# Flamingo block on one core: the order of W1's loads, who splits W1, and who copies transposed probabilities for two sequences

### What does this kernel compute?

```python
x = x + tanh(g_xattn) * attention(layernorm(x), ctx, ctx)     # softmax(mask(q k^T)) v, then w_out
X = layernorm(x).reshape(-1, 512).astype(float16)
D = gelu(dot(X.astype(float32), W0.T) + bias0).astype(float16)   # 2048 wide
E = dot(D.astype(float32), W1.T) + bias1
x = x + tanh(g_ffn) * E.astype(float16)
```

### What does the change do?

The loads of W1 are put ahead of the first four fetches of W0 for group 1 in the DMA queue's order. GpSimd casts W1's chunks 0 to 7 and also splits chunks 6 and 7; ScalarE casts chunks 8 to 15, four of them behind the activations of places 52 to 55 and four between the exponentials of stage 7. VectorE splits 0 to 5 in stage 6 (it split 0 to 11 there), and 8 to 15 in stage 7 (it split 12 to 15 there). In stages 6 and 7, that is for sequences 5 and 6, ScalarE makes all four copies of the transposed probabilities; before, it made two and VectorE two. Semaphores are divided by engine to match.

```diff
@@ -52,9 +52,14 @@
 SPLIT_EARLY = 8
 W0_CASTS = {-1: range(0, 2), 0: range(2, 5), 1: range(5, 6), 2: range(6, 7), 3: range(7, 8)}
 W0_SUBS = {0: range(0, 5), 5: range(5, 8)}
-W1_CASTS = {5: range(0, 4), 6: range(4, 12), 7: range(12, 16)}
-W1_SUBS_BEHIND = {PLACES * 6 + 2: range(0, 2), PLACES * 6 + 3: range(2, 4), PLACES * 6 + 4: range(4, 6),
-                  PLACES * 6 + 5: range(6, 9), PLACES * 6 + 6: range(9, 12), PLACES * 7 + 1: range(12, 16)}
+
+
+W1_POOL = 8
+W1_CASTS = {5: range(0, 6), 6: range(6, W1_POOL)}
+W1_POOL_SUBS = range(6, W1_POOL)
+W1_ACT_CASTS = {PLACES * 6 + 4: (8,), PLACES * 6 + 5: (9,), PLACES * 6 + 6: (10,), PLACES * 6 + 7: (11,)}
+W1_SUBS_BEHIND = {PLACES * 6 + 2: (0, 1), PLACES * 6 + 3: (2,), PLACES * 6 + 4: (3,), PLACES * 6 + 5: (4,),
+                  PLACES * 6 + 6: (5,), PLACES * 7: (8, 9), PLACES * 7 + 1: range(10, 16)}
 
 
 def first_unit(place):
@@ -90,6 +95,11 @@
 def sums_apart(s):
 
     return (2, 3) if s < SEQS and first_unit(PLACES * s + 2) else ()
+
+
+def copied_by_act(s):
+
+    return (0, 1, 2, 3) if s < EARLY + 2 else (0, 2)
 
 
 def after(eng, semaphore, value):
@@ -220,7 +230,9 @@
         x_copied = sem("x_copied")
         w0_hi_done = sem("w0_hi_done")
         w0_split = sem("w0_split")
-        w1_hi_done = sem("w1_hi_done")
+        w1_hi_pool = sem("w1_hi_pool")
+        w1_hi_act = sem("w1_hi_act")
+        w1_split_pool = sem("w1_split_pool")
         w1_split = sem("w1_split")
         hidden_summed = sem("hidden_summed")
         hidden_rounded = sem("hidden_rounded")
@@ -301,12 +313,12 @@
                 load(f + 1)
                 store_w0(f)
             load(9)
-            for f in range(W0_RING):
-                fetch_w0(1, f)
             for c in range(FC):
                 if SPLIT_EARLY + c < FC:
                     store_w0(SPLIT_EARLY + c)
                 load_w1(c)
+            for f in range(W0_RING):
+                fetch_w0(1, f)
             for group in range(FFN_GROUPS):
                 if group:
                     for f in range(W0_RING, FC):
@@ -363,7 +375,11 @@
 
             def cast_w1(c):
                 pool.wait_ge(w1_landed[c], 16)
-                nc.gpsimd.tensor_copy(w_split[:, c, 0:D], w_raw[:, c, D:2 * D]).then_inc(w1_hi_done, 1)
+                nc.gpsimd.tensor_copy(w_split[:, c, 0:D], w_raw[:, c, D:2 * D]).then_inc(w1_hi_pool, 1)
+                if c in W1_POOL_SUBS:
+                    pool.wait_ge(w1_hi_pool, c + 1)
+                    nc.gpsimd.tensor_tensor(w_split[:, c, D:2 * D], w_raw[:, c, D:2 * D],
+                                            w_split[:, c, 0:D].bitcast(FP32), ALU.subtract).then_inc(w1_split_pool, 1)
 
             nc.gpsimd.memset(ident[:, :], 0.0).then_inc(const_zeroed, 1)
             nc.gpsimd.memset(ident16[:, :], 0.0).then_inc(const_zeroed, 1)
@@ -388,9 +404,6 @@
             for s in range(SEQS + 1):
                 if s + 1 < SEQS:
                     rope(s + 1)
-                if s > EARLY + 1:
-                    for c in W1_CASTS.get(s, ()):
-                        cast_w1(c)
                 if s < SEQS:
                     scale_probs(s, 0)
                     scale_probs(s, 1)
@@ -442,6 +455,10 @@
                 act.wait_ge(w0_raw_landed[f], 16)
                 nc.scalar.activation(w_split[:, f, 0:D], w_raw[:, f, D:2 * D], ACT.Copy)\
                     .then_inc(w0_hi_done, 1)
+
+            def cast_w1(c):
+                act.wait_ge(w1_landed[c], 16)
+                nc.scalar.activation(w_split[:, c, 0:D], w_raw[:, c, D:2 * D], ACT.Copy).then_inc(w1_hi_act, 1)
 
             def copy_x(j):
                 act.wait_ge(x_transposed, j + 1)
@@ -500,12 +517,19 @@
                 if s > EARLY:
                     if s < SEQS:
                         copy_queries(s)
-                    copy_probs(s - 1, 0)
-                    copy_probs(s - 1, 2)
+                    for g in copied_by_act(s - 1):
+                        copy_probs(s - 1, g)
                     activate(place)
                     if s < SEQS and first_unit(place):
                         load_table(ACT.Exp, 2 * s)
-                if s < SEQS:
+                if s == EARLY + 2:
+                    cast_w1(12)
+                    cast_w1(13)
+                    exponentials(s, (0, 1))
+                    cast_w1(14)
+                    cast_w1(15)
+                    exponentials(s, (2, 3))
+                elif s < SEQS:
                     exponentials(s, (0, 1, 2, 3))
                 if first_unit(place + 1):
                     load_table(ACT.Gelu, 2 * s + 1)
@@ -516,6 +540,8 @@
                     activate(place + p)
                     if s == EARLY:
                         cast_w0(SPLIT_EARLY + p)
+                    for c in W1_ACT_CASTS.get(place + p, ()):
+                        cast_w1(c)
                     for j, behind in x_transposes(s):
                         if p == behind:
                             copy_x(j)
@@ -637,7 +663,10 @@
                                         w_split[:, f, 0:D].bitcast(FP32), ALU.subtract).then_inc(w0_split, 1)
 
             def split_w1(c):
-                dve.wait_ge(w1_hi_done, c + 1)
+                if c < W1_POOL:
+                    dve.wait_ge(w1_hi_pool, c + 1)
+                else:
+                    dve.wait_ge(w1_hi_act, c - W1_POOL + 1)
                 nc.vector.tensor_tensor(w_split[:, c, D:2 * D], w_raw[:, c, D:2 * D],
                                         w_split[:, c, 0:D].bitcast(FP32), ALU.subtract).then_inc(w1_split, 1)
 
@@ -724,10 +753,13 @@
             for s in range(EARLY, SEQS + 1):
                 place = PLACES * s
                 if s > EARLY:
-                    copy_probs(s - 1, 1)
-                    copy_probs(s - 1, 3)
+                    for g in range(GROUPS):
+                        if g not in copied_by_act(s - 1):
+                            copy_probs(s - 1, g)
                     widen(place)
                 finish(place)
+                for c in W1_SUBS_BEHIND.get(place, ()):
+                    split_w1(c)
                 if s + 1 < SEQS:
                     normalise(s + 1)
                 if s < SEQS:
@@ -907,7 +939,10 @@
                     if t == 0:
                         pe.wait_ge(hidden_ready, FC * group + f + 1)
                         if group == 0:
-                            pe.wait_ge(w1_split, f + 1)
+                            if f in W1_POOL_SUBS:
+                                pe.wait_ge(w1_split_pool, f - W1_POOL_SUBS[0] + 1)
+                            else:
+                                pe.wait_ge(w1_split, f + 1 if f < W1_POOL else f + 1 - len(W1_POOL_SUBS))
                     for half in range(2):
                         last = nc.tensor.matmul(ps_ffn[t % 2][:, :], hidden[:, f, t * P:(t + 1) * P],
                                                 w_split[:, f, half * D:(half + 1) * D],
```

### What did one profiled run look like?

The page is one execution under the profiler, slowest core; times in us unless marked ns, Lnnn a source line. Parts: engine busy times, 40 slices in busy tenths (PEclk is TensorE's granted clock), DMA queues, the critical chain, the costliest instruction groups (busy, mean ns, idle before and its releaser), DMA issues.

```text
span 421.0 us, 7026 instructions
## 1 busy us (share of the span) xinstructions
PE 396.5 (94%) x2244; PEld 283.9 (67%) x2244; DVE 256.0 (61%) x959; ACT 215.6 (51%) x665; POOL 171.4 (41%) x178
## 2 busy tenths in 40 slices
PE   8389998999959999999999999999999999999995
PEld 3355556575745777768586777768686767888884
DVE  5898888998898475483947274583845232322121
ACT  2788887968535153574957162675856101333000
POOL 4668883734949345180817254170803100000000
PEclk9799999999997999999999999999999999999999
DMA  6994000499710120437380110246370000683001
GB/s 175 336 370 148 2 3 0 145 366 414 271 50 2 37 77 25 129 129 232 112 269 22 56 59 26 76 144 218 132 255 2 25 26 25 225 292 108 26 25 50
DMA packets 28212, 53.51 MB, mean 127 GB/s; under 512 B 3088, under 2 KB 13456, under 8 KB 28048
## 3 DMA queue, kind: packets, MB, share of 16 engines
q1 hardware_dynamic: 27456, 52.97, 37.3%
q10 hardware_dynamic: 720, 0.10, 0.1%
HBM read 40.48 MB, written 12.58 MB: 126 GB/s over the span
## 4 chain that ended last, share of the span: by engine, by line
PE 65%; ACT 11%; DVE 9%; POOL 8%; issue 5%; DMA 2%; SPq 0%; POOLq 0%; DVEq 0%; ACTq 0%
PE bank L912 29%; PE bank L895 21%; PE bank L858 6%; ACT probs L438 4%; PE bank L812 4%; ACT L468 2%; POOL probs_odd L361 2%; ACT probs L435 2%; PE bank L846 2%; PE bank L830 2%; DVE w_split L641 2%; DMA ctx_ring<-in_ctx 2%; POOL probs L361 2%; DVE probs L564 1%; ACT hidden L464 1%
## 5 line engine op out<-in xcount | busy, mean ns | idle before, releaser
L912 PE MATMUL bank<-w_split,hidden 128*128 128x512 f32 x512 | 130.1, 407 | 0.0
L912 PEld LDWEIGHTS bank<-w_split,hidden 128*128 128x128 f32 x512 | 95.2, 190 | 29.5 <-issue 8.7
L895 PE MATMUL bank<-x_t,w_ring 128*128 128x512 f32 x384 | 93.2, 398 | 0.3
L895 PEld LDWEIGHTS bank<-x_t,w_ring 128*128 128x128 f32 x384 | 71.1, 188 | 21.6 <-issue 5.3
L438 ACT ACTIVATE probs<-probs,minus_max 128x128 f32<-128x128 f32 x176 | 67.9, 388 | 21.0 <-DVE minus_max L564 21.0
L464 ACT ACTIVATE hidden<-bank,bias 128x512 f16<-128x512 f32 x64 | 43.9, 686 | 63.3 <-PE bank L895 58.5
L361 POOL TENSOR_TENSOR probs<-probs,inv_sum 128x512 f32<-128x512 f32 x54 | 61.5, 1159 | 29.8 <-DVE inv_sum L587 29.8
L858 PE MATMUL bank<-w_out,mixed_t 128*128 128x512 f32 x128 | 58.5, 599 | 4.3 <-DVE mixed_t L610 4.2
L656 DVE CAST hidden<-hidden 128x512 fp32r<-128x512 f16 x64 | 32.6, 516 | 49.0 <-ACT hidden L464 49.0
L349 POOL TENSOR_TENSOR qk_cos<-qk_normed,rope_cos 128x640 f32<-128x640 f32 x15 | 23.3, 1556 | 93.5 <-DVE qk_normed L553 93.5
L564 DVE CUSTOM_DVE_ANT_0 probs<-bank,causal 128x128 f32<-128x128 f32 x224 | 49.2, 285 | 9.5 <-PE bank L830 9.5
(11 more groups left out here) (74 smaller groups left out, 459.4 us busy)
## 6 DMA issues: line engine op xcount, KB each, us to landing
w_ring<-w_split_out SPq DMA_DIRECT2D x48, 512.0 KB, 4.2
w_raw<-in_w_t SPq DMA_DIRECT2D x32, 256.0 KB, 6.5
w_split_out<-w_split SPq DMA_DIRECT2D x16, 512.0 KB, 7.5
x_ring<-in_x SPq DMA_DIRECT2D x16, 256.0 KB, 3.4
out<-x_ring SPq DMA_DIRECT2D x16, 256.0 KB, 2.0
ctx_ring<-in_ctx SPq DMA_DIRECT2D x16, 64.0 KB, 3.4
w_out<-in_w_out_t SPq DMA_DIRECT2D x1, 1024.0 KB, 8.3
norm_w<-in_q_norm_w SPq DMA_DIRECT2D x1, 256.0 KB, 3.4
```

What stands on the lines that cost most here:

```text
L895: last = nc.tensor.matmul(ps_ffn[f % 2][:, :], halves[:, cols], x_t[:, k, :], start=(k == 0 and half == 0), stop=(k == KC - 1 and half == 1))
L912: last = nc.tensor.matmul(ps_ffn[t % 2][:, :], hidden[:, f, t * P:(t + 1) * P], w_split[:, f, half * D:(half + 1) * D], start=(f == 0 and ...
```

### How long did it take before?

| | before |
|---|---|
| median of 3 runs | 423.58 us |
| profiled execution, its time | 422.77 us |
| its span | 421.0 us |
| PE busy | 396.5 us (94%) |
| PEld busy | 283.9 us (67%) |
| DVE busy | 256.0 us (61%) |
| ACT busy | 215.6 us (51%) |
| POOL busy | 171.4 us (41%) |
| the chain that ended last | PE 65%, ACT 11%, DVE 9%, POOL 8% |

### Did it help?

The edit saved 1.6% of the run time.

| | before | after |
|---|---|---|
| median | 423.55 us (4 runs, 421.5 to 423.93) | 416.37 us (4 runs, 416.25 to 416.92) |
| ratio to before | | 0.9843, 95% interval 0.981 to 0.9875 |
| profiled execution, its span | 422.77 us, 421.0 us | 416.25 us, 414.2 us |
| PE, DVE, ACT, POOL busy | 396.5, 256.0, 215.6, 171.4 us | 394.9, 252.7, 221.7, 167.7 us |

The kernel is 7.2 us faster, and the work on the engines hardly changed: ScalarE has 6 us more, VectorE 3 and GpSimd 4 us less. The gain is a gap that closed. These are TensorE's rows in the timeline of the changed kernel from stage 7's first unit to stage 8's first transposes (start us, us, engine, line, operation, idle before it and its releaser).

A forecast was written before the change was run, and what follows sets the result against it. The prediction took TensorE to bound the kernel nearly everywhere, except at stage 7's start, where the scores wait for VectorE. Gains of 4.7, 1.0, 0.9 and 0.8 us (7.4) less 0.8 gave 423.6 - 6.6 = 417.0 us, range 415.0 to 419.8.

The forecast's parts named there:

- the sum: Around stage 7: 7.4 us won, 0.8 us taken off for a wait there, so 423.6 - 6.6 = 417.0 us.
- The wait ahead of the scores goes down to 0.4 us, 4.7 us won: Start of stage 7: ScalarE's four copies end near 121.4, so TensorE's wait of 5.08 us falls to about 0.4.
- The clock stays full: 1.0 + 0.9 + 0.8 = 2.7 us: Stage 7, without long idle: 1.0 us won on the scores, 0.9 on the values, 0.8 on the unit behind them.
- Eight splits on VectorE in stage 7 cost 0.8 us: Stage 7: eight splits at 0.63 us each, six just ahead of units needing chunks 12 to 15; a 0.8 us wait.
- Behind stage 7 the gain stays: After stage 7: TensorE is busy without a gap, so the 6.6 us gain stays to the end.
- The earlier loads only keep GpSimd's casts from becoming the new wait: W1's loads, moved earlier: they only stop GpSimd's casts becoming the new wait; no size given.

### Why was the prediction right?

Predicted were 417.0 us with 415.0 to 419.8 as the range, faster by over 1% with 0.82; measured 416.37 us, ratio 0.9843 (0.981 to 0.9875). The main mechanism was right; two terms of the sum were off, and the load order was underrated.

The main cause: at the start of stage 7 TensorE waited 5.08 us for VectorE's two copies of the transposed probabilities, queued behind VectorE's splits of W1, and then worked for a while at a lower clock. The change takes six splits out of that queue and gives the copies to ScalarE; the earlier loads of W1 keep GpSimd from holding both up. The wait falls to 1.03 us and the slow work goes with it: 4.05 + 2.56 = 6.61 of the 6.75 us by which stage 8 starts sooner. Point by point:

- **The wait ahead of the scores goes down to 0.4 us, 4.7 us won.** Right in kind, 4.05 us in size. ScalarE's copies ended at 121.73 and not near 121.4. These are ScalarE's rows in the changed kernel:

```profile
117.92 0.69 ACT L481 ACTIVATE hidden<-bank,bias 128x512 f16<-128x512 f32 x1 [1.23 <-DVE hidden L685]
118.50 0.62 ACT L461 ACTIVATE w_split<-w_raw 128x512 fp32r<-128x512 f32 x1
...
119.66 2.07 ACT L441 ACTIVATE probs_t<-bank 128x512 f32<-128x512 f32 x4
```

  The copies start 0.63 us later than the 119.03 of the kernel before. Of this, 0.52 is the cast of W1 ahead of them, which was put at 0.3 in the sum, and 0.11 is the last activation, which began at 117.81 before. The four copies took 2.07 us and not 2.2. (The sum's own terms, 119.03 + 0.3 + 2.2, make 121.5 and not 121.4.) TensorE's unit ahead of the scores ended 0.15 us sooner than assumed, and 0.14 us lie between the end of the copies and the start of the scores; neither was in the sum. VectorE's widening of the hidden layer, which the last activation waits for, took 1.50 us beside GpSimd's new subtractions and 0.83 beside GpSimd's casts before. The sum counted neither this cost nor the head start that it used up, some 1.3 us for two widenings (an estimate, twice 1.50 - 0.83).
- **The clock stays full: 1.0 + 0.9 + 0.8 = 2.7 us.** Right; 2.56 us in the traces (for the scores, the 1.0 set a row of 2.09 us from one view against 1.10 from another; like against like it is 0.92). It was shown apart from the rest: with dummy matmuls filling the old wait, and nothing else changed, the scores started no sooner (126.31 against 126.12), the granted clock stayed at 1.00, and the kernel took 420.57 us (ratio 0.9948, 0.9927 to 0.9969). The Trainium skill, "TensorE: Matmul & The Clock Gate", section "What's actually happening", says that the array's clock falls when TensorE has been idle and is released by activity; the traces of the kernel before and of this run agree: 0.80 in the 13 us around the idle time, and 1.00 with it filled.
- **Eight splits on VectorE in stage 7 cost 0.8 us.** This step missed: TensorE did not wait for a split there at all in the changed kernel. With two of the copies back on VectorE it did, for 0.38 us, so the margin is small.
- **Behind stage 7 the gain stays.** Right: 6.75 us at stage 8's start, 6.8 us in the span.
- **The earlier loads only keep GpSimd's casts from becoming the new wait.** The mechanism is right, but "only" hides the part whose removal cost the most, and it was given no price. With the four fetches of W0 put back ahead of W1's loads, and nothing else, the changed kernel took 422.67 us (ratio 0.9998, 0.9978 to 1.0019): no gain left. GpSimd casts six chunks ahead of stage 6's rotary products, and with the fetches first its sixth cast comes 4.0 us later, and the inverse root, for which VectorE's normalisation waits, 4.3 us. ScalarE's copies then end at 125.98, where VectorE's ended at 125.97 before the change. The order alone, in the kernel before, is worth 0.8% (419.9 us, ratio 0.9924, 0.9895 to 0.9952): there GpSimd's four casts already held VectorE up, 1.4 us by the traces, and that was not in the prediction.

The errors were opposite: 0.65 us too much for the wait and 0.14 for the clock, against 0.8 us taken off for a wait in stage 7 that did not come. That 6.6 us in the sum and 6.61 in the traces agree so closely is luck.

How the parts share the gain: they overlap and do not add up. ScalarE's copies alone, in the kernel before, gave 419.72 us (0.9923, 0.9901 to 0.9945): the copies came sooner but the mixed values then were late. With everything but ScalarE's extra copies the time was 418.3 us (0.9885, 0.9843 to 0.9927); whether they are worth 2 us within the change or less is not settled, as that interval overlaps the full change's. The dealt-out casts and splits were not tried alone; the run with the order put back had them, and ScalarE's copies, and gained nothing.

### What carries over to other kernels?

When a wait of several us on TensorE is taken away, add the slow work behind it to the gain: compare the steps just behind the wait with the same steps a stage later. Follow a queue back to its head before giving work to it: six casts in GpSimd's queue cost nothing while their data landed early, and the whole gain when 2 MB of transfers stood ahead in the DMA queue, whose data was first used 88 us after their issue. When parts of a change act on the same wait, test each by taking it out as well as by adding it alone; here the load order was worth 0.8% added alone and 1.5% when taken out.

### What did the runs show of the hardware?

VectorE's widening (128x512, float16 to float32r, all in SBUF) depends on what GpSimd is doing. In the changed kernel it takes 0.41 us with GpSimd idle, and beside GpSimd's subtraction:

```profile
113.75 1.35 POOL L381 TENSOR_TENSOR w_split<-w_raw,w_split 128x512 fp32r<-128x512 f32 x1
113.88 1.51 DVE L685 CAST hidden<-hidden 128x512 fp32r<-128x512 f16 x1
...
115.94 1.60 POOL L381 TENSOR_TENSOR w_split<-w_raw,w_split 128x512 fp32r<-128x512 f32 x1
116.32 1.50 DVE L685 CAST hidden<-hidden 128x512 fp32r<-128x512 f16 x1
...
119.28 0.41 DVE L685 CAST hidden<-hidden 128x512 fp32r<-128x512 f16 x1
```

The first starts 0.13 us after GpSimd's instruction and ends 0.29 us after that one's end (115.39 against 115.10); the second ends 0.28 us after (117.82 against 117.54). The Trainium skill, "SBUF — State Buffer", section "Who interferes with whom", says that such a cast can use a pair of ports that GpSimd shares, and that whoever issues first holds the pair for its whole instruction while the other is fully blocked. These rows agree within 0.13 us: both casts end soon after GpSimd's instruction does, though sooner than the 0.41 us that the whole cast takes alone. A split that VectorE gave to GpSimd saves VectorE 0.68 us, and the cast beside it took 1.1 us more than with GpSimd idle, or 0.67 more than the 0.83 beside GpSimd's casts in the kernel before. So VectorE won little or nothing by these two splits (an estimate from these rows). Leaving them on VectorE was not tried.

The clock's cost does not follow from the length of one wait alone. In the kernel before, the granted clock was 0.99 from 117 to 125, in which TensorE's idle time began, and 0.50 from 125 to 131. After 5.08 us of idle time three steps were slow (2.09, 1.94, 2.91 us), after 3.39 us two (1.99, 1.85), after waits of 1.46, 0.70 and 2.59 us close together the scores barely (1.29) and then the values and the unit (1.94, 2.69), and after waits of 1.91 and 2.29 us with 4 us of work between them, none; the granted clock was 1.00 there. It also differs by execution: over 24 runs of the kernel before, the mean granted clock was 0.980 to 0.987 and the times 425.31 to 421.48 us, so the 2.56 us are those of one trace.
